# Statistics of two tiles in one bn_stats, relu of attention on GpSimd, and a new order of the steps

## The edit

The mean and variance of a tile came from one bn_stats per tile (count, mean and squared deviations of its even and of its odd elements) and one bn_aggr per tile, which joins the two halves. Now one bn_stats reads two tiles with their elements interleaved, so that its even half is one tile and its odd half the other; bn_aggr is gone, and GpSimd, which adds eps to the variance, also divides by 128. Attention's relu (with minus 1) moves from VectorE to GpSimd. The maximum with zero in `guard_args` becomes a reduction over pairs whose second element is a zero written once. Loads of table values go without their bounds check at run time. The lists of steps of GpSimd, ScalarE, TensorE and VectorE have new lags and a new order; TensorE's and the ends of VectorE's are shown.

```diff
-                table[0:1, bass.ds(G.n * Q, Q)], engines=[eng.engine], min_val=0, max_val=largest)[1]
+                table[0:1, bass.ds(G.n * Q, Q)], engines=[eng.engine], min_val=0, max_val=largest,
+                skip_runtime_bounds_check_because="the table is made on the chip and capped there")[1]
...
-                    pool.tensor_scalar(veps[:, c], mv[:, c, 1], EPS, None, ALU.add).then_inc(s_veps, 1)
+                    pool.tensor_scalar(veps[:, c], mv[:, c, 2], 1.0 / F, EPS, ALU.mult, ALU.add).then_inc(s_veps, 1)
...
+                def relu_h(G):
+                    wait_apart(pool, s_hh, G.n + 1, s_passed)
+                    if from_group(G, 2):
+                        wait_apart(pool, s_xr, G.n - 1, s_passed)
+                    pool.tensor_scalar(hr[G.p][:], hh[G.p][:], 0.0, -1.0, ALU.max, ALU.add).then_inc(s_hr, 1)
...
                 run_steps(pool, [
-                    (SEAM + 8, put), (5, h_out), (2, rstd_batches), Experts(EXPERTS + 7, scatter), (3, V_low(1)),
-                    (SEAM - 5, rstd_of2), (5, x_plus_relu), (2, V_low(0))])
+                    (3, V_low(1)), (SEAM - 4, rstd_of2), (4, h_out), (SEAM + 9, put), (4, relu_h),
+                    Experts(EXPERTS + 8, scatter), (4, x_plus_relu), (2, rstd_batches), (2, V_low(0))])
...
                 run_steps(pe, [
-                    Experts(EXPERTS + 5, load_experts), Experts(EXPERTS + 5, expert(0, 0)),
-                    Experts(EXPERTS + 5, expert(0, 1)), (4, ei_head(0)), (4, ei_head(1)),
-                    Experts(EXPERTS + 5, expert(0, 2)), (SEAM + 2, transposes2), Experts(EXPERTS + 5, expert(0, 3)),
-                    (3, transposes), Experts(EXPERTS + 5, expert(1, 0)), Experts(EXPERTS + 4, hidden(3, 0)),
-                    Experts(EXPERTS + 5, expert(1, 1)), Experts(EXPERTS + 4, hidden(3, 1)),
-                    Experts(EXPERTS + 5, expert(1, 2)), Experts(EXPERTS + 3, transposes4),
-                    (SEAM + 3, hidden_chunks((2, 3))), Experts(EXPERTS + 5, expert(1, 3)), (5, sum_tiles((0, 1))),
-                    Experts(EXPERTS + 5, expert(2, 0)), Experts(EXPERTS + 4, hidden(3, 2)), (4, ei_head(2)),
-                    (SEAM + 4, gate), Experts(EXPERTS + 5, expert(2, 1)), Experts(EXPERTS + 5, expert(2, 2)),
-                    Experts(EXPERTS + 5, expert(2, 3)), Experts(EXPERTS + 5, expert(3, 0)), (3, project),
-                    Experts(EXPERTS + 5, expert(3, 1)), Experts(EXPERTS + 5, expert(3, 2)),
-                    Experts(EXPERTS + 5, expert(3, 3)), Experts(EXPERTS + 3, hidden(0, 0)), (4, ei_head(3)),
-                    Experts(EXPERTS + 3, hidden(1, 0)), Experts(EXPERTS + 3, hidden(1, 1)), (3, guard_rows),
-                    Once(SEAM + 21, total_counts), Experts(EXPERTS + 3, hidden(1, 2)),
-                    Experts(EXPERTS + 3, hidden(0, 1)), Experts(EXPERTS + 3, hidden(0, 2)),
-                    (SEAM + 3, hidden_chunks((0, 1))), (SEAM + 5, rank), Experts(EXPERTS + 3, hidden(2, 0)),
-                    (5, sum_tiles((2, 3))), Experts(EXPERTS + 3, hidden(2, 1)), (3, guard_back),
-                    Experts(EXPERTS + 3, hidden(2, 2)), (SEAM + 4, logits_back)], *LOOP1)
+                    Experts(EXPERTS + 11, load_experts), (3, transposes), Experts(EXPERTS + 10, hidden(0, 1)),
+                    Experts(EXPERTS + 11, expert(0, 0)), Experts(EXPERTS + 11, expert(0, 1)),
+                    (SEAM + 4, hidden_chunks((0, 1))), Experts(EXPERTS + 10, hidden(0, 2)),
+                    Experts(EXPERTS + 11, expert(0, 2)), Experts(EXPERTS + 10, hidden(3, 0)), (5, sum_tiles((0, 1))),
+                    Experts(EXPERTS + 11, expert(0, 3)), Experts(EXPERTS + 10, hidden(2, 0)),
+                    Experts(EXPERTS + 11, expert(1, 0)), (4, ei_head(2)), Experts(EXPERTS + 11, expert(1, 1)),
+                    Experts(EXPERTS + 10, hidden(3, 1)), Experts(EXPERTS + 11, expert(1, 2)),
+                    Experts(EXPERTS + 10, hidden(3, 2)), (3, project), Experts(EXPERTS + 11, expert(1, 3)),
+                    Once(SEAM + 22, total_counts), (SEAM + 5, logits_back), (3, ei_head(1)), (3, guard_rows),
+                    Experts(EXPERTS + 9, transposes4), (5, sum_tiles((2, 3))), Experts(EXPERTS + 11, expert(2, 0)),
+                    (3, guard_back), (SEAM + 2, transposes2), (3, ei_head(3)), Experts(EXPERTS + 11, expert(2, 1)),
+                    Experts(EXPERTS + 10, hidden(2, 1)), Experts(EXPERTS + 11, expert(2, 2)),
+                    (SEAM + 3, hidden_chunks((2, 3))), Experts(EXPERTS + 11, expert(2, 3)),
+                    Experts(EXPERTS + 10, hidden(2, 2)), (SEAM + 4, gate), Experts(EXPERTS + 11, expert(3, 0)),
+                    (SEAM + 5, rank), Experts(EXPERTS + 11, expert(3, 1)), Experts(EXPERTS + 11, expert(3, 2)),
+                    (3, ei_head(0)), Experts(EXPERTS + 9, hidden(1, 0)), Experts(EXPERTS + 11, expert(3, 3)),
+                    Experts(EXPERTS + 9, hidden(1, 1)), Experts(EXPERTS + 9, hidden(1, 2)),
+                    Experts(EXPERTS + 9, hidden(0, 0))], *LOOP1)
...
+                def stats_of_pair(out, pair):
+                    return dve.bn_stats(out, x_all[:, pair, 0:F].rearrange("p q f -> p f q"))
+
                 def stats_of(n):
                     dve.wait_ge(s_x[n], 16)
-                    for q in range(Q):
-                        last = dve.bn_stats(stats[n % 2][:, q, :], x_all[:, n * Q + q, 0:F])
-                    last.then_inc(s_bn, 1)
-                    dve.wait_ge(s_bn, n + 1)
-                    for q in range(Q):
-                        last = dve.bn_aggr(mv[:, n * Q + q, :], stats[n % 2][:, q, :])
+                    for q in range(n * Q, (n + 1) * Q, 2):
+                        last = stats_of_pair(mv[:, q:q + 2, :], slice(q, q + 2))
                     last.then_inc(s_mv, 1)
...
-                    dve.tensor_scalar(held[G.p][:], shifted[G.p][:, 1], 0.0, None, ALU.max).then_inc(s_args, 1)
+                    dve.tensor_reduce(held[G.p][:], or_zero[G.p][:], AX.X, ALU.max).then_inc(s_args, 1)
...
                 run_steps(dve, [
-                    Experts(EXPERTS + 1, normalise4(2)), Experts(EXPERTS + 1, normalise4(3)),
...
-                    (SEAM - 2, split_weights), Experts(EXPERTS, normalise4(1))])
...
+                    (SEAM + 4, one_hot), Experts(EXPERTS + 8, normalise4(0)), Experts(EXPERTS + 8, normalise4(1)),
+                    (SEAM, split_weights), Experts(EXPERTS + 10, combine(0)), Experts(EXPERTS + 8, normalise4(2)),
+                    Experts(EXPERTS + 8, normalise4(3))])
```

More of the change, by code:

```diff
@@ L69 @@
 ROW = F + 4
+WEIGHT, MEAN, RSTD, TOKEN = F, F + 1, F + 2, F + 3
 STEEP = 2.0 ** 100
@@ L181, in build @@
         H_sb = [sb(f"H{i}", [P, KC, GT]) for i in range(2)]
-        stats2 = [sb(f"p2_stats{i}", [P, Q, 6]) for i in range(2)]
         veps2 = [sb(f"p2_veps{i}", [P, Q]) for i in range(2)]
@@ L224, in build @@
         ahead = sb("ahead", [1, E])
-        stats = [sb1(f"stats{i}", [P, Q, 6]) for i in range(2)]
-        mv = sb1("mv", [P, TILES, 2])
+        mv = sb1("mv", [P, TILES, 3])
         veps = sb1("veps", [P, TILES])
@@ L247, in build @@
         shift = sb1("shift", [P, TILES])
-        shifted = [sb1(f"shifted{i}", [P, 2, Q, H]) for i in range(2)]
+        shifted = [sb1(f"shifted{i}", [P, Q, H]) for i in range(2)]
+        or_zero = [sb1(f"or_zero{i}", [P, Q, H, 2]) for i in range(2)]
         held = [sb1(f"held{i}", [P, Q, H]) for i in range(2)]
@@ L280, in build @@
         s_bd = sem("bd_cleared")
+        s_zero = sem("zeros_beside_e")
         s_gw = sem("gate_weights_cleared")
@@ L286, in build @@
         s_wa = sem("wa_ready")
-        s_bn = sem("stats_of_tiles")
         s_mv = sem("mean_var_ready")
@@ L328, in build @@
         s2_const = sem("p2_constants")
-        s2_bn = sem("p2_stats_of_tiles")
         s2_mv = sem("p2_mean_var_ready")
@@ L455, in _ @@
                 pool.memset(minus1[:], -1.0).then_inc(s_const, 1)
+                for i in range(2):
+                    pool.memset(or_zero[i][:], 0.0).then_inc(s_zero, 1)
                 pool.wait_ge(s_const, 1)
@@ L464, in rstd_of @@
                     pool.wait_ge(s_mv, end)
-                    pool.tensor_scalar(veps[:, c], mv[:, c, 1], EPS, None, ALU.add).then_inc(s_veps, 1)
-                    pool.tensor_tensor(mneg[:, c], mv[:, c, 0], minus1[:, c], ALU.mult).then_inc(s_mneg, 1)
+                    pool.tensor_scalar(veps[:, c], mv[:, c, 2], 1.0 / F, EPS, ALU.mult, ALU.add).then_inc(s_veps, 1)
+                    pool.tensor_tensor(mneg[:, c], mv[:, c, 1], minus1[:, c], ALU.mult).then_inc(s_mneg, 1)
                     pool.wait_ge(s_veps, batch + 1)
@@ L516, in _ @@
                           allow_small_or_imprecise_dtypes=True).then_inc(s2_const, 1)
-                pool.iota(x_all[:, :, ROW - 1], pattern=[[P, TILES]], base=0, channel_multiplier=1,
+                pool.iota(x_all[:, :, TOKEN], pattern=[[P, TILES]], base=0, channel_multiplier=1,
```

(65 more changed lines are left out.)

## The computation

```python
def gnn(x, adj, W, a):
    Wh = jnp.einsum('bnf,hfd->bhnd', x, W)
    ei = jnp.einsum('bhnd,hd->bhn', Wh, a[:, :hs])
    ej = jnp.einsum('bhnd,hd->bhn', Wh, a[:, hs:])
    e = ei[:, :, :, None] + ej[:, :, None, :]
    e = jnp.where(e > 0, e, 0.2 * e)
    e = jnp.where(adj[None, None] > 0, e, MASK_VAL)
    att = jax.nn.softmax(e, axis=-1)
    h = jnp.einsum('bhij,bhjd->bhid', att, Wh)
    return jax.nn.elu(h.transpose(0, 2, 1, 3).reshape(B, N, H * hs))

def ffn(x, W1, b1, Wg, bg, Wd, bd):
    Hd = jax.nn.gelu(xf @ W1 + b1, approximate=False)
    probs = jax.nn.softmax(Hd @ Wg + bg, axis=-1)
    assign = jnp.argmax(probs, axis=-1)
    for e in range(8):
        y = Hd @ Wd[e] + bd[e]
        out = out + jnp.where((assign == e)[:, None], probs[:, e:e + 1] * y, 0.0)
    return out

x = x + gnn(layernorm(x), adj, W, a)
x = x + ffn(layernorm(x), W1, b1, Wg, bg, Wd, bd)
```

## Where the time went without the edit

| | before |
|---|---|
| time, median of 3 runs (lowest to highest) | 443.42 us (441.25 to 443.83) |
| time of the profiled execution, its span | 442.87 us, 440.9 us |
| TensorE (matmul) busy | 368.6 us, 84% of the span |
| VectorE busy | 342.3 us, 78% |
| ScalarE busy | 324.3 us, 74% |
| GpSimd busy | 259.6 us, 59% |
| GpSimd: hh, product of 128x512 | 16 of 1120 ns |
| GpSimd: xr, sum of 128x512 | 16 of 1544 ns |
| GpSimd's longest waits: for rows of the expert stage to scatter | 46.5 us |

### Profiler output for the unedited kernel

How to read it: one execution, slowest core, us unless ns; L and a number is a source line. 1 busy time by engine, 2 the same in 40 slices (tenths; PEclk the granted TensorE clock), 3 DMA queues, 4 the chain that set the end, 5 groups by cost and what they waited for, 6 DMA issues and landing times. The chain is left out here.

```text
span 440.9 us, 11883 instructions
## 1 busy us (share of the span) xinstructions
PE 368.6 (84%) x3470; PEld 242.7 (55%) x3471; DVE 342.3 (78%) x1210; ACT 324.3 (74%) x701; POOL 259.6 (59%) x279
## 2 busy tenths in 40 slices
PE   0888899889899877697999998589869999999950
PEld 0455566656566554443555553356557676767750
DVE  4769999999999999685868868579558787878620
ACT  2397899989898978699999996177547767677710
POOL 4325356476776666577877777655615555555652
PEclk9999999999999999898999999589969999999985
DMA  7950000000000000000111111422322222222100
GB/s 193 305 150 1 1 3 2 1 0 0 1 0 1 4 0 1 2 0 11 43 43 54 49 57 50 112 62 75 93 63 80 72 77 67 73 65 71 49 30 0
DMA packets 27730, 21.61 MB, mean 49 GB/s; under 512 B 5520, under 2 KB 24469, under 8 KB 27684
## 3 DMA queue, kind: packets, MB, share of 16 engines
q1 hardware_dynamic: 22112, 12.36, 11.4%
q0 software_dynamic: 4352, 8.53, 5.7%
q10 hardware_dynamic: 1220, 0.16, 0.3%
HBM read 11.91 MB, written 9.65 MB: 49 GB/s over the span
## 5 line engine op out<-in xcount | busy, mean ns | idle before, releaser
L548 POOL DMA_INDIRECT out<-yo,idx_out x72 | 71.1, 987 | 63.7 <-DVE yo L1318 46.5
L627 ACT ACTIVATE steep<-psum,eh 128x256 bf16<-128x256 f32 x192 | 75.1, 491 | 13.4 <-DVE C L1053 13.1
L541 POOL DMA_INDIRECT lists<-x_all,place x64 | 64.7, 1011 | 25.3 <-issue 25.3
L773 PE MATMUL psum<-xTs,Wa1rep 128*128 128x512 f32 x128 | 68.3, 638 | 0.9 <-ACT steep L627 0.9
L487 POOL TENSOR_TENSOR Vlo<-V,Vhi 128x528 f16<-128x528 f32 x32 | 42.1, 1318 | 43.7 <-ACT Vhi L604 43.7
L933 PE MATMUL psum<-Wd_lo,H_hi 128*128 x288 | 63.5, 228 | 4.1 <-issue 3.8
L935 PE MATMUL psum<-Wd_hi,H_lo 128*128 x288 | 61.9, 223 | 0.0
L934 PE MATMUL psum<-Wd_hi,H_hi 128*128 x288 | 61.8, 222 | 0.0
L695 ACT ACTIVATE psum<-psum,b_sb 128x512 f32<-128x512 f32 x72 | 46.4, 662 | 17.6 <-PE psum L905 17.4
L1306 DVE TENSOR_TENSOR H_lo<-psum,H_hi 128x512 f16<-128x512 f32 x72 | 47.7, 680 | 1.6 <-ACT H_hi L704 1.6
L704 ACT ACTIVATE H_hi<-psum 128x512 f16<-128x512 f32 x72 | 42.8, 596 | 1.9
(11 more groups left out here) (171 smaller groups left out, 998.5 us busy)
## 6 DMA issues: line engine op xcount, KB each, us to landing
xg<-lists SPq DMA_DIRECT2D x72, 66.0 KB, 1.9
x_all<-in_x SPq DMA_DIRECT2D x16, 256.0 KB, 5.4
out<-yo,idx_out POOLq DMA_INDIRECT x72, 2.3
lists<-x_all,place POOLq DMA_INDIRECT x64, 2.4
lists<-nobody SPq DMA_DIRECT2D x9, 66.0 KB, 7.2
adj_i<-in_adj SPq DMA_DIRECT2D x1, 256.0 KB, 5.8
W_sb<-in_L_ffn_W SPq DMA_DIRECT2D x1, 256.0 KB
a_sb<-in_L_gnn_a ACTq DMA_DIRECT2D x1, 128.0 KB, 4.4
```

The source lines that it names most:

```text
L541: pool.indirect_dma_start(out=lists[:, :], out_offset=bass.IndirectOffsetOnAxis(ap=place[G.p][:, q:q + 1], axis=0), in_=x_all[:, G.n * Q + ...
L548: pool.indirect_dma_start(out=out[:, :], out_offset=bass.IndirectOffsetOnAxis(ap=idx_out[G.p][:, q:q + 1], axis=0), in_=yo[G.p][:, q, :], ...
L627: last = act.activation(steep[h % 2][:, b, jt, :], ei_ps[h][:, b * N:(b + 1) * N], ACT.Relu, bias=eh[G.p][:, 2, JT * b + jt, h:h + 1], sca ...
L773: pe.matmul(ei_ps[h][:], Wa1rep[:, h, :], xTs[G.p][:], start=True, stop=True).then_inc(s_ei[h], 1)
```

## A guess before measuring

VectorE was taken to pace the attention stage and TensorE to bind the expert stage. 443 - 9 - 2 (work off VectorE) - 7 (expert order) - 1 (bounds checks), seam nothing, gave about 424 us, between 412 and 438.

## On the chip

Run time went down by 3.6%.

The changed kernel takes 425.55 us in the median of 4 runs (424.43 to 428.54), the kernel before 442.34 us on the same chip: a ratio of 0.964 (95% interval 0.957 to 0.971), or 16.8 us less.

What follows compares the result with a forecast made beforehand.

Steps and rivals of the forecast that it cites:

- the bounds checks: Loads of table values: dropping their run-time bounds checks may add a gain of 1 us.
- the order of the expert products: Expert stage: a hidden product behind nearly every second chunk saves 0.07 us on about eight chunks a group, 7 us.
- the work taken from VectorE: Attention stage: paired statistics and the moved relu free 17 us of VectorE, counted as 9, plus 2 from the first 40 us.
- the seam: Between the stages: counted as nothing, give or take 5 us.
- its way to the other side: GpSimd's chain keeps attention at 10 us a group, seam loses some 6 us, expert gain lost: 449 us; slower, 0.07.
- GpSimd's relu: Attention stage: the moved relu adds about 1 us a group to GpSimd, estimated from hh's 1120 ns; GpSimd has room.

## Afterwards

### Why the prediction was right in its time and wrong in its terms

The forecast of 424 us lies close to the 425.55 measured, and its range holds it. But it was a sum of four terms: 1 us for the bounds checks, 7 for the order of the expert products, 11 for the work taken from VectorE, and nothing for the seam, where routing goes over into the expert stage. The runs give about 15, nothing, 12.5 and a loss of some 12. Only one term came near its size, and that the errors nearly cancelled was luck.

**The main cause is the bounds check of the table loads.** The prediction gave its removal 1 us, and named no row for it. Taking it alone out of the kernel before gave 426.6 us from 441.2; putting it alone back into the changed kernel gave 441.1 us from 425.6. So 15 of the 17 us are the check, and all the rest of the change together (441.1 us against 442.3 on the same chip) can't be told from nothing. The check that costs stands in TensorE's own stream, ahead of the four experts of each group. (SyncE's loads of row addresses have the same check, but with the checks back neither VectorE nor TensorE waited for rows between 330 and 390 us.) In the expert stage TensorE is the engine that is waited for (VectorE waited 13.7 of these 60 us for its products), so a pause there is paid 18 times: with the check put back, one product of a group starts 1.29 us after the product ahead of it, without it 0.22 us, and a group takes 7.33 us instead of 6.30.

The step that failed is the size of this term. TensorE's timeline of the kernel before, at one load of the table (start, duration, line, operands):

```profile
364.60 0.38 PE L905 MATMUL psum<-p_xT_hi,W_hi 128*128 128x512 f16 x1
365.54 0.23 PE L933 MATMUL psum<-Wd_lo,H_hi 128*128 x1 [0.56 <-issue]
...
365.81 0.23 PE L933 MATMUL psum<-Wd_lo,H_hi 128*128 x1
```

This gap of 0.94 us is one of the longest. In the median of 17 groups the first expert product starts 0.41 us after the product ahead of the load, and 0.22 us with the check alone taken out. The rest is behind the load: the five chunks (of three products each) up to the next product of the hidden layer take 1.42 us, and 0.89 us without the check. So the wait named in the profile, 3.8 us of "issue" in the whole execution, is the smaller part of what the check costs.

**The order of the expert products was given 7 us and is worth none.** With the old order put back into the changed kernel the time was 425.75 us. The failed step was to read the slow chunks of the kernel before, one every 0.24 us instead of 0.16, as what a long run of expert products costs. Half of those slow chunks stood right behind the load. Without the check the old order's chunks behind the load start 0.17 us apart. The four slow ones that remain later in a group would cost 4 x 0.07 = 0.3 us, an estimate from these intervals, but the groups come 6.32 us apart in one order and 6.30 in the other; where the 0.3 us go, no run shows.

**VectorE's relief was given 11 us, would have been worth 12.5, and was lost again to the new lists.** Statistics in pairs and the relu on GpSimd, under the lists of before and with the checks, took 428.7 us instead of 441.2. The size was right, the place less so: groups came 9.4 us apart in attention instead of 9.8, and the first sum of attention (x plus elu) stood 7.8 us sooner, where the prediction had put 2 us for the first 40. Under the new lists the same work, with the checks, took 441.1 us. Two things differ under them, and the traces put the time at the second.

First, VectorE's instructions are stretched by GpSimd's. The sums of a group still come out 9.8 us apart, as before. In the changed kernel C's construction from steep and mask, with both inputs in SBUF, ran from 104.27 to 105.94 us in one group, while GpSimd's subtraction for Vlo ran from 103.75 to 105.39 us. Over all of them (duration in ns, least, median, most):

```profile
L1059 DVE SCALAR_TENSOR_TENSOR C<-psum,eh,mask x64: 472/475/485, 18.1 to 166.8; 128x256 bf16<-128x256 f32 x64
L1065 DVE TENSOR_TENSOR C<-steep,mask x48: 668/682/1768, 22.0 to 172.5; 128x1024 bf16<-128x1024 bf16 x48
```

The form with one input in PSUM is never stretched; the form with two in SBUF is either undisturbed or up to 1.1 us late. Eleven of the 48 took 1.67 us; each began while a subtraction for Vlo ran and ended 0.55 us behind it. The Trainium skill, in "SBUF — State Buffer", section "SBUF: two separate sides", says that a GpSimd instruction that reads SBUF and a VectorE instruction with two SBUF inputs share a pair of ports under an exclusive lock: whichever starts first keeps it for the whole instruction. The trace agrees for Vlo: behind its end C takes another 0.55 us, no more than the 0.68 of an undisturbed C, as if it had waited for that end. It does not for the relu: two C's took 1.37 us together from 99.67 us on, the second of them wholly within a relu of GpSimd (99.28 to 101.20 us). So it is Vlo, and hardly the relu that was moved, that stretches C. What is stretched depends on what the lists put side by side, and the mean of C went from 738 ns under the old lists to 937 ns under the new ones with equal work.

Second, the seam. Before the expert stage can start, VectorE has to write the first of its tables, which say where each group's rows stand. The new lists put the tables late in routing and the expert stage's first rows behind all of routing on VectorE: the tables stand 6 us ahead of routing's last places (271.6 and 277.9 us) instead of 18 us (273.8 and 292.1). The queue that loads the rows shows it in its waits (from 240 to 300 us of the changed kernel):

```profile
SPq L428 <- DVE expert_i L1245: 9.4, 1, 9.4
```

Before, the same load waited for the rows' own transfers to land and no longer. So routing ends 14 us sooner while the first transposes of the expert stage come 2 us sooner. The prediction had counted the seam as nothing, give or take 5 us.

With equal work and the checks in both, the old and the new lists end routing at the same time (last places at 277.7 us), and attention's last sum comes 4 us sooner under the new ones (187.9 us instead of 192.2), stretched instructions and all. But the tables stand at 271.6 us instead of 260.4, and the first transposes of the expert stage at 279.3 instead of 267.4. So the 12 us that the new lists cost appear at the seam; what the stretching costs by itself no run shows. The prediction had named this danger, attention keeping its period and the seam losing overlap, as its way to the other side; in outline that is what the new lists did, and the 15 us of the checks outweighed it. The old lists with pairs and relu but without the checks were not run, so whether they would be faster still is open.

GpSimd's relu was put at about 1 us in the prediction, from a product of the same shape; it takes 1.9 us, against 0.42 on VectorE. It had room, as forecast: GpSimd is busy 34.4 of 40 us.

### What to carry to other kernels

Look for checks, assertions and other scalar instructions in the queue of the engine that bounds a stage, and price them by the time from the last product ahead of them to the same product some chunks later, not by the wait that the profile names; better still, take them out alone. When work moves off a full engine, ask which of its remaining instructions will now run beside the receiver's, and compare their mean durations before counting the saving. Then follow the saving to the start of the next stage: here routing ended 14 us sooner and the expert stage began 2 us sooner. When a change bundles several things, a sum that comes out right proves none of its terms: the checks taken out alone, and all of the change but them, showed what the sum had not.

### What the runs showed of the hardware that was not expected

- A load of four checked table values costs TensorE 0.8 to 1 us a group (7.15 instead of 6.33 us in the kernel before, 7.33 instead of 6.30 in the changed one): a gap between two products (0.41 us instead of 0.22 in the median before, 1.29 instead of 0.22 at the place shown after the change), and late chunks behind the load (five in 1.42 us instead of 0.89).
- A VectorE instruction with two SBUF inputs (C) that began while GpSimd's subtraction for Vlo ran took 1.67 us instead of 0.68; one that ran wholly within GpSimd's relu was not held up.
- The same relu of 128x512 in f32 takes 1.92 us on GpSimd and 0.42 us on VectorE.
- One bn_stats over two interleaved tiles takes 417 ns, 1.5 times that of one tile (279 ns), and needs no bn_aggr.
